# Vision tower with two scan layers: y sums in other slots, one decoder product turned into a GpSimd sum

**Profiler page.** One profiled execution on the slowest core, in us unless ns is written; L12 is line 12 of the kernel. 1 busy time (PEld: TensorE's weight loads), 2 busy tenths in 40 slices (PEclk: granted clock), 3 DMA queues, 4 the chain that ended last, 5 costly groups with the idle time before them and its releaser, 6 DMA issues. The chain is left out here.

```text
span 4009.2 us, 81795 instructions
## 1 busy us (share of the span) xinstructions
PE 3572.3 (89%) x28641; PEld 1787.5 (45%) x28641; DVE 2817.8 (70%) x3987; ACT 2686.3 (67%) x4835; POOL 2210.2 (55%) x1604
## 2 busy tenths in 40 slices
PE   4899999999999999999999984899999999995998
PEld 2233333333333333333333321566666666664998
DVE  2688888888888988888898883244445444434666
ACT  1688888888888888888888862455555555542554
POOL 1577777777777777777777762023333333323444
PEclk8899999999999999999999985799999999977999
DMA  9654445555444555544455002011111111102332
GB/s 103 61 54 49 51 49 54 57 57 57 49 47 49 54 57 57 57 48 47 51 54 57 5 5 71 25 33 37 38 38 42 37 35 41 33 28 62 95 94 77
DMA packets 255080, 201.96 MB, mean 50 GB/s; under 512 B 47602, under 2 KB 245433, under 8 KB 254680
## 3 DMA queue, kind: packets, MB, share of 16 engines
q1 hardware_dynamic: 235368, 162.91, 33.6%
q0 software_dynamic: 12544, 28.69, 2.0%
q10 hardware_dynamic: 6768, 5.15, 0.5%
HBM read 156.29 MB, written 42.79 MB: 50 GB/s over the span
## 5 line engine op out<-in xcount | busy, mean ns | idle before, releaser
L421 POOL TENSOR_TENSOR hc<-h_ring,c_st 128x870 f32<-128x870 f32 x688 | 1289.4, 1879 | 573.1 <-DVE h_ring L413 493.3
L413 DVE TENSOR_TENSOR_SCAN h_ring<-a,dx_ps 128x870 f32<-128x870 f32 x688 | 1352.8, 1966 | 29.0 <-ACT a L398 5.5
L406 DVE TENSOR_TENSOR dx_ps<-dx_ps,b_st 128x870 f32<-128x870 f32 x688 | 727.3, 1057 | 311.3 <-PE dx_ps L304 311.2
L304 PE MATMUL dt_ps<-dt,spread 32*128 32x435 f32 x2752 | 815.0, 583 | 7.8 <-ACT a L398 6.2
L398 ACT ACTIVATE a<-dt_ps,a_neg 128x432 f32<-128x432 f32 x1376 | 772.1, 615 | 47.1 <-PE dt_ps L304 46.7
L304 PE MATMUL dx_ps<-dtx,spread 32*128 32x435 f32 x2752 | 694.1, 580 | 29.9 <-DVE h_ring L413 29.6
L1217 DVE TENSOR_REDUCE mx<-s_ps 128x4 f32<-128x580 f32 x320 | 243.9, 763 | 531.2 <-PE s_ps L1186 527.6
L304 PEld LDWEIGHTS dx_ps<-dtx,spread 32*128 32x128 f32 x2752 | 210.1, 185 | 474.1 <-issue 372.8
L388 PE MATMUL y_ps<-hc,gather 128*32 128x435 f32 x2752 | 340.8, 568 | 88.1 <-POOL hc L421 85.2
L1292 POOL TENSOR_TENSOR oT<-o_sb,rec 128x290 f32<-128x290 f32 x128 | 99.8, 802 | 480.1 <-ACT rec L1284 480.1
L304 PEld LDWEIGHTS dt_ps<-dt,spread 32*128 32x128 f32 x2752 | 290.7, 186 | 84.5 <-ACT a L398 69.1
(11 more groups left out here) (292 smaller groups left out, 5774.7 us busy)
## 6 DMA issues: line engine op xcount, KB each, us to landing
xg<-in_x_dram SPq DMA_DIRECT2D x387, 143.0 KB, 7.1
xg<-in_x_dram SPq DMA_DIRECT2D x387, 137.5 KB, 14.4
rows_c<-rows SPq DMA_DIRECT2D x152, 129.0 KB
h<-outb SPq DMA_DIRECT2D x43, 217.5 KB, 15.5
hT<-h SPq DMA_DIRECT2D x32, 290.0 KB, 3.0
hW<-h SPq DMA_DIRECT2D x32, 256.0 KB, 3.3
rows<-rows_b,where_int POOLq DMA_INDIRECT x160
out_dram<-res_c,target POOLq DMA_INDIRECT x152
```

The lines of the kernel that those rows point to most:

```text
L304: return pe.matmul(out, spread[32 * r:32 * (r + 1), q, :, :].rearrange("d e n -> d (e n)"), src[32 * r:32 * (r + 1), :], start=True, stop= ...
L406: nc.vector.tensor_tensor(u.rearrange("p (k t) -> p k t", k=2), dx_ps[j % 2][:, :].rearrange("p (k t) -> p k t", k=2)[:, :, 0:T], b_st[l][ ...
L413: nc.vector.tensor_tensor_scan(h[r][:, :, :].rearrange("p k t -> p (k t)"), a[r][:, :, :, :].rearrange("p k g l -> p (k g l)"), u, 0.0, AL ...
L421: nc.gpsimd.tensor_tensor(hc[j][:, :, :], h[r][:, :, :], c_st[l][:, :].rearrange("p (o t) -> p o t", o=1).broadcast_to([P, 2, T]), ALU.mul ...
```

**Starting point.**

| | before |
|---|---|
| time, median of 3 runs | 4042.81 us (4027.09 to 4046.95) |
| the profiled execution | 4010.98 us, span 4009.2 us |
| busy in the span | TensorE 89%, VectorE 70%, ScalarE 67%, GpSimd 55% |
| busy from 1400 to 2000 us | TensorE 550.4, VectorE 527.5, ScalarE 494.4, GpSimd 438.9 us |
| granted TensorE clock, 1400 to 2000 us | 0.97 |
| one VectorE product by B (L406), 688 in all | 1057 ns |
| one scan (L413), 688 in all | 1966 ns |
| one GpSimd sum or product of 128x435 (L554, L558) | 1123 and 1104 ns |
| ScalarE idle before copies of image columns, ended by the image DMA | 9.5 us in the whole run |

**Task.**

```python
h = patches @ W.T + b + pos                  # 128 images, 145 tokens, D = 128
x = layernorm(h)
for i in range(2):                           # the two scan layers
    Bm, Cm = x @ W_B[i] + b_B[i], x @ W_C[i] + b_C[i]          # N = 16 states
    dt = softplus(x @ W_dt[i] + b_dt[i])
    a, u = exp(dt[..., None] * A[i]), (dt * x)[..., None] * Bm[:, :, None, :]
    s = scan(s_t = a_t * s_(t-1) + u_t)      # along the tokens
    y = einsum('bln,bldn->bld', Cm, s) + D_skip[i] * x
    y = layernorm(gelu(y) @ W_mix[i] + b_mix[i]) * ln_g[i] + ln_b[i]
    x = x + y
h = h + x @ W_dec + b_dec                    # the decoder
...                                          # then attention and routed experts, not touched here
```

**Modification.** The y sums of a round stood in slots 4, 5 and 7, and in slot 1 of the next round; they now stand in slots 4 and 6, and in slots 0 and 2 of the next round. The decoder took three products into one PSUM group (yn, the layer's input, and h0); GpSimd now adds the first two into a new tile `top`, and two products are left. In the very first round the second group's embedding moves from slot 3 to slot 7, and the copies of the third group's image columns (the first four) move from slots 6 and 7 to the end of slot 7.

```diff
@@ post_pool_norm (GpSimd)
             nc.gpsimd.tensor_tensor(yn[:, :], yc[:, :], rstd[:, :], ALU.mult).then_inc(yn_made, 1)
+            if l:
+                pool.wait_ge(yn_made, s + 1)
+                nc.gpsimd.tensor_tensor(top[:, :], yn[:, :], hin_of(1, g), ALU.add).then_inc(top_made, 1)
@@ post1_pe_dec (TensorE)
-            pe.wait_ge(yn_made, s + 1)
-            pe.wait_ge(hin_next, g + 1)
+            pe.wait_ge(top_made, g + 1)
             pe.wait_ge(mm_free, taken)
-            pe.matmul(mm, w_dec[:, :], yn[:, :], start=True, stop=False)
-            pe.matmul(mm, w_dec[:, :], hin_of(1, g), start=False, stop=False)
+            pe.matmul(mm, w_dec[:, :], top[:, :], start=True, stop=False)
             pe.matmul(mm, ident[:, :], flat(h0[g % 4]), start=False, stop=True).then_inc(dec_mm, 1)
@@ copied_in
-            return [(g, es) for slot, es in COPIES[r % 2] if slot == j and g < ngroup]
+            return [] if r == 0 else [(g, es) for slot, es in COPIES[r % 2] if slot == j and g < ngroup]
@@ the slots of TensorE
-                    if post is not None and j == 1:
-                        sum_two(pe, post[1], 6)
+                    if post is not None and j in (0, 2):
+                        sum_two(pe, post[1], 4 + j)
                     if pairs is not None and j == 4:
                         begin_y(pe, *pairs)
                         sum_two(pe, pairs[1], 0)
-                    if pairs is not None and j in (5, 7):
-                        sum_two(pe, pairs[1], j - 3)
+                    if pairs is not None and j == 6:
+                        sum_two(pe, pairs[1], 2)
...
-                    if r == 0 and j == 3:
+                    if r == 0 and j == 7:
                         pe.wait_ge(emb_read, 1)
                         embed(pe, 1, None, range(HALF_E))
@@ the slots of ScalarE
-                    if r == 0 and j == 5:
-                        take_embedded(act, 1, None)
...
+                    if r == 0 and j == 7:
+                        take_embedded(act, 1, None)
+                        copy_columns(act, 2, range(HALF_E // 2))
```

More of the change, by code:

```diff
@@ L127, in ssm_layers @@
         yn = sb("yn", [D, T])
+        top = sb("top", [D, T])
         outb = sb("outb", [D, G, L])
@@ L290, in ssm_layers @@
                              "hin0_made", "dec_mm", "out_made", "out_stored"))
-        mm_free = sem("mm_free")
+        mm_free, top_made = sem("mm_free"), sem("top_made")
         flat = lambda t: t[:, :, :].rearrange("d g l -> d (g l)")
@@ L605, in copied_in @@
             g = r // 2 + 2
-            return [(g, es) for slot, es in COPIES[r % 2] if slot == j and g < ngroup]
-        def parts_before_y(emb):
-            return parts_done(ngroup - 1) if emb is None else part_of(*emb) + 1
+            return [] if r == 0 else [(g, es) for slot, es in COPIES[r % 2] if slot == j and g < ngroup]
         def pairs_before(pre, pairs):
```

**Forecast.** VectorE was taken to set the pace in the scan layers, its gaps being waits for TensorE's spread of dtx. Slot 7's 64 us, remaining gaps' 30 and the start's 3 made 97 us off 4042.8: about 3948 us, between 3890 and 4003.

**Effect.** Faster: a run takes 3.7% less time than it did.

| | before | after |
|---|---|---|
| time, median | 4038.2 us (4027.09 to 4046.95) | 3890.77 us (3880.45 to 3898.15) |
| ratio | | 0.9634, 95% interval 0.9599 to 0.967 |
| the profiled execution | 4010.98 us | 3886.95 us, span 3885.1 us |
| busy from 1000 to 2000 us | TensorE 917.3, VectorE 880.5 us | TensorE 962.6, VectorE 924.8 us |
| pairs scanned from 160 to 2240 us | 619 | 652 |

The medians differ by 147 us, the profiled executions by 124 us (that of before was faster than every timed run in the table). In the profiled executions the scan stage holds all of it: the next stage's first load is issued at 2476.66 us before and at 2349.09 us after. The kernel before was timed again beside each set of runs: 4042.81 us in the first table, 4038.2 us here, 4036.31 us beside most experiments and 4033.32 us beside the last one built, with the second size of added products.

What follows compares the result with a forecast made beforehand.

Steps and rivals of the forecast that it cites:

- Slot 7 before the decoder: Most crowded slot: losing wait, sum and one product, some 2.6 us, covers VectorE's 1.48 us gap; 64 us over 43 couples.
- The remaining gaps: VectorE's other gaps, 4.4 us a couple: later sums find hc ready; 0.7 us net a couple, 30 us.
- A gap behind slot 2 in every round: Slot 2 holds a sum and the 3.15 us embedding in a 3.02 us slot, so a gap stays every round.
- The sum that GpSimd adds for the decoder lies off the path: The decoder's added GpSimd sum, 1.1 us by its neighbours of the same shape, lies off the path.
- The start: First round: the second group's embedding and the image copies no longer hold back the first decays; 3 us.
- The way to a slower kernel: Slot 2 overflows 1.5 us more in 86 rounds, gelu late: 130 us new gaps, 4075 us; slower given 0.04.

Runs made afterwards that it cites:

- the second size of added products: Kernel before plus 77-column constant products: two in slots 1 and 6, four in slot 7 (layer-0 rounds), four in slot 3 (every round); 3968.67 us, ratio 0.986.

**Why the prediction was right on the direction and short on the size.**

The main cause of the 147 us is the later place of the y sums. Moved alone, with the decoder's three products kept, they took the kernel from 4036.31 to 3897.14 us, against 3890.77 us for the whole change. They work in two ways; the size of the first is worked out from the traces, that of the second was measured by itself.

- **The slots.** Slot 7 of the layer-0 round lost a wait of 1.02 us and a sum of 0.94 us, and six gaps of VectorE, 4.68 us in all, became one of 2.95 us. An undisturbed couple of a layer-0 and a layer-1 round went from 52.84 to 51.21 us, 1.63 x 43 = 70 us.
- **The clock.** TensorE stood idle for 0.67 to 1.03 us ahead of two sums in each couple of rounds, waiting for hc (GpSimd's product, which the sum collects), and its granted clock fell from 2.4 to 1.2 GHz in 16 of the 55 such waits from 600 to 2100 us, about 20 us at half clock in each 500 us. With sums that find their hc ready there is no fall in that range. When small products filled the waits of the old kernel, with its slots and its 52.86 us couple unchanged, the kernel took 3968.67 us: 57 us faster by its ratio, interval 25 to 88 us. TensorE's other wait, of up to 1.1 us ahead of the mix product, was filled in that run too, but it is not what the falls hang on: with one sum of the changed kernel put back in slot 1 that wait is there again in every round (32.2 us in 39), and the clock stays at 1.00.

70 + 57 = 127 us of the 147 us; the rest lies within the intervals. The start of the next stage in the profiled executions, which differ by 124 us, gives 44 us for the filled waits and 84 us for what the whole change has beyond them.

The prediction said 3948 us and gave 3890 to 4003 us. Its terms add up to 97 us, and 97 us off 4042.8 us is 3946 us; the slip of 2 us changes nothing. The time is 3890.77 us, 0.8 us inside the range, and two of the four runs (3886.95 and 3880.45 us) lie below it. That it fell inside is luck, as a part of the gain that was worth some 57 us stood in no term. Point by point:

- **Slot 7 before the decoder: right, with a part too many.** It said that TensorE's wait, the sum and one product leave this slot and so close VectorE's gap of 1.48 us, 64 us in 43 couples. The gap is gone. The product's part in it was not needed: with the sums alone moved and three products kept the gap is gone as well, as the wait and the sum alone are 1.9 us.
- **The remaining gaps: the term was mis-sized, and its reason incomplete.** It took 4.4 us a couple in small gaps and expected 0.7 us net back, 30 us. These 4.4 us were an average from 1000 to 2000 us, 5.9 us a couple in all less the 1.48. An undisturbed couple had only 4.68 us of gaps in all; the rest of the 5.9 us was made by half clock (with the waits filled and the clock up, the average was 89.3 us in 38 rounds, 4.7 us a couple). After the change all gaps come to 59.4 us in 39 rounds, 3.05 us a couple, so that 5.9 - 1.5 - 3.05 = 1.35 us came back, 58 us in 43 couples, twice what was forecast. The prediction counted the hc waits as time alone and had no term for the clock, though its profile showed 0.97 over 600 us. That is the step that failed.
- **A gap behind slot 2 in every round, because a sum and an embedding stand in one slot: half wrong.** It stands only in the layer-0 round, 2.95 us each. There TensorE enters slot 2 late: in slot 1 it waits 0.57 us for ScalarE, and its spread of dt runs after the spread of dtx (1.50 us) instead of beside it. In the layer-1 round TensorE is early enough to take a sum of 0.94 and an embedding of 3.15 us in one slot.
- **The sum that GpSimd adds for the decoder lies off the path: true only because the y sums moved.** In the kernel after, the decoder waits 0.38 us for it. With this part alone, 4078.81 us were measured, 1.1% slower than before: the sum stood ahead of the hc that slot 7 needed, TensorE's wait grew from 1.02 to 2.21 us, and the clock fell 31 instead of 16 times (0.96 instead of 0.98 on average from 600 to 2100 us).
- **The start, where an embedding and image copies move out of the way of the first decays: 3 us forecast, 1.4 us found.** The first scan starts at 74.8 instead of 89.5 us, but ScalarE then waits 13.65 us for the images of the third group, ahead of the second pair's decay; the fourth scan starts at 102.80 instead of 104.23 us.
- **The way to a slower kernel, a crowded slot 2 and a gelu that comes late behind its sum, did not come.** ScalarE's gelu held the mix product five times between 1000 and 2400 us, by 3.3 us in all, and the mix product's wait for h_half, the copy that ScalarE makes ahead of it, went from 38.0 us in 37 rounds to 3.9 us in 39.

The Trainium skill, "TensorE: Matmul & The Clock Gate", Part 1, says that the throttled clock is the default and that activity lifts the throttle. The same page of the Trainium skill, under "A second HAM failure mode: psum-queue depth-cycling", tells of a kernel whose brief idle times between groups of matmuls make the clock swing between its two levels. This case's traces agree: the clock fell in waits of 0.67 to 1.03 us for hc, and it stayed up when the waits were filled.

**What to carry to other kernels.**

A kernel can lose time to TensorE's clock even in a stage where TensorE is busy nine tenths of the time, as this one lost 1.4%: read the granted clock in stretches of 5 to 10 us and look for products of double length, before a gap on another engine is put down to crowding. Put consumers that merely collect results (here the y sums) a slot later than their data, so that the in-order engine never stands in front of them. Work taken off TensorE gains nothing where the replacement is queued on another engine ahead of what TensorE waits for next (here 4078.81 against 4036.31 us); move the waiting step first.

**What the runs showed of the hardware that was not expected.**

- With less work on TensorE the kernel was slower: one product of 0.73 us fewer in each couple, and a GpSimd sum of 1.10 us in its place, 4078.81 against 4036.31 us. With more work it was faster: 656 added small products, 3968.67 against 4033.32 us.
- A fall of the clock in a crowded slot reached VectorE in full: from the start of slot 7's sum to the next spread, one sum and three products, TensorE took 6.24 instead of 3.26 us (from 1508.13 us against from 1453.68 us), and VectorE's gap behind it went from 1.48 to 4.46 us, 2.98 us more in both.
- Waits of TensorE of the same length did not act alike: of the waits before the change, the clock fell only in those for hc (16 of 55 from 600 to 2100 us) and in none of the 56 for h_half, which were up to 1.1 us long.
- A product of 77 columns took 0.235 us (1.18 us for five) where one of 435 columns took 0.73 us: 5.6 times fewer columns, but only 3.1 times less time.
